# Attention after a mixture of experts: its norm and key norms by chunk, own tokens picked later, unread matmuls behind more key blocks

## The chip, the cores and the metric

The program runs on the 8 cores of one Trainium2 chip, without any exchange between them. Cores 0 to 3 are one die, 4 to 7 the other. The time of a run is that of its slowest core, in device microseconds (us). The engines of a core are TensorE (PE; PEld is its loading of weights), VectorE (DVE), ScalarE (ACT), GpSimd (POOL) and SyncE (SP, which issues most transfers). Each runs its own list of instructions in order, and semaphores tie the lists together.

## The reference, cut to what matters

```python
x = x + mamba(layernorm(x))          # (2, 1024, 128), 4 layers
x = x + experts(layernorm(x))        # 8 experts, all computed, the top 2 weighted
x = x + attention(layernorm(x))
x = x + experts(layernorm(x))

def attention(x):                    # 16 heads of 8, m = 32 random features
    phi = lambda h: concat([cos(h @ rf.T), sin(h @ rf.T)]) * exp(-sum(h * h) / 2) / sqrt(m)
    Q, K, V = heads(x @ wq.T), heads(x @ wk.T), heads(x @ wv.T)
    KV, Z = phi(K).T @ V, sum_over_tokens(phi(K))
    return merge(phi(Q) @ KV / max(phi(Q) @ Z, 1e-6)) @ wo.T
```

## The kernel before

Each batch row of 1024 tokens is held by the four cores of a die. All four compute the state space layers, the first expert layer and the keys and values of the attention for all 1024 tokens; from the attention's queries on, each core goes on with its own 256 tokens only. Features lie on the 128 partitions and tokens along the free dimension, in two chunks of 512 (`CHUNKS` is 2, `T` is 512, `P` is 128, so `PER_CHUNK` is 4 blocks of 128 tokens to a chunk, 8 blocks in all, `TB`).

The first expert layer (`ffn_tensor`, `drain`) walks 16 steps g of (expert, chunk). Step 14 is the last expert on chunk 0, step 15 on chunk 1. For each, PE makes the output in one bank (L431, L434 and at last L438), and `drain` on DVE copies the routing weights out (L651), multiplies the output with them (L655) and adds the product to the tokens x (L661; semaphore `e1.acc` counts these).

The norm ahead of the attention is norm number 2. For each chunk: PE takes the mean (`ln_mean`, L212), DVE subtracts it (`ln_center`, L253), ACT squares (`ln_square`, L242), PE sums the squares by token (`ln_variance`, L185). Then DVE scales the variances (L199), POOL takes the power -1/2 (L205), PE spreads the result over the partitions (`ln_spread`, L192) and DVE multiplies (`ln_scale`, L272). In the kernel before, norm 2 takes both chunks through each of these steps before the next, with one power for both, and starts when step 15 is added.

The attention (`att_tensor`, `att_scalar`, `att_vector`, `att_pool`) projects the keys of a chunk (L747 into a bank, ACT copies to `a_kT` with L832). Its work goes by units u of the feature angles: units 0 to 7 are the key blocks, 8 to 11 are four groups of heads of the queries. For a unit, PE makes the angles (`angles`, L754 for keys and L758 for queries, in one of four banks `f_ps`), ACT the rounded multiples of 2 pi (`multiples`, L841), DVE the remainder in three operations (`reduce`, L886, L889, L892), POOL clips it (L876), ACT takes the sine, the absolute value and the cosine (`sines`, L852, L854, L856), and PE multiplies with the values of that block: 8 matmuls of 36 columns for the sine, 8 for the cosine (`keys`, L787; a float32 matmul stands as two instructions in the trace). The queries' units multiply with the masked sum (`queries`, L800). A core's own tokens are picked from the chunk's four quarters with four DVE operations (`pick`, L1941 and L1944), for the normalized tokens ahead of the keys' squares, and for x behind the last unit. The norms of keys and queries come from squares summed by PE (`norms`, L766), their exponential (L862, which needs another ACT table than the sines) and `scales`, and the values are scaled with them (`values`, L908) before the first key block can be multiplied. `busy` (L382) issues matmuls whose result nobody reads; there are two behind each of units 4 to 7 and one behind each of 8 to 11.

Of the kernel before, what the change touches and what calls it, by code (L numbers as in the profile page):

```python
# [25 lines left out]
P = 128  # L26
# [118 lines left out]
ROOT_OF = {(0, 0): 1, (0, 1): 1, (1, 0): 2, (1, 1): 3, (2, 0): 4, (2, 1): 4, (3, 0): 5}  # L145
# [142 lines left out]
def early_root(dve, s, ln, c):  # L288
    blocks = slice(c * T // P, (c + 1) * T // P)
    dve.wait_ge(s.var, norm_done(EARLY, c))  # L290
    root_input(dve, s.newton, ROOT_OF[EARLY, c] - 1, ln.e[:, blocks], norm_variances(ln, EARLY, c))


def early_power(pool, s, k, ln, c):
    blocks = slice(c * T // P, (c + 1) * T // P)
    root_power(pool, s.newton, ROOT_OF[EARLY, c] - 1, k, ln.e[:, blocks], ln.y[:, blocks], T // P)

# [97 lines left out]
def ffn_tensor(pe, e, s, f, xn, ln_out, ln_count, split, norm=()):  # L395
# [26 lines left out]
    def output(g, with_weights):  # L422
# [5 lines left out]
        for b in range(HB):  # L428
# [5 lines left out]
            pe.matmul(y_ps, f.wl[ex][:, rows[b]], gh[:, b, :], start=False, stop=False)  # L434
        for b in range(HB):
# [255 lines left out]
SCALES_AT = 2  # L691
MASK_AT = TB + GROUPS - 1
# [50 lines left out]
def att_tensor(pe, s, k, a, f, xn, own_xn, ln_out, ln_before, own_ready):  # L743
# [17 lines left out]
    def norms():  # L761

        pe.wait_ge(s.sq, CHUNKS + 1)
        for b in range(NB):
            sq = a.ksq[:, b * P:(b + 1) * P] if b < TB else a.qsq[:, (b - TB) * P:(b - TB + 1) * P]
            mm = pe.matmul(a.o_ps[:, b * HEADS:(b + 1) * HEADS], sq, a.w[:, A_HS:A_HS + HEADS], start=True, stop=True)  # L766
        mm.then_inc(s.nrm_ps, 1)

    def values(c):
        pe.wait_ge(s.qk, CHUNKS + 1)  # L770
# [32 lines left out]

    angles(0)
    pe.wait_ge(own_ready, SHARE)
    pe.wait_ge(s.qk, 1)
    pe.matmul(a.ps[0][:, 0:OWN], a.w[:, 0:P], own_xn[:], start=True, stop=True).then_inc(s.qk_ps, 1)
# [17 lines left out]
    pe.wait_ge(s.oT, 1)  # L825
    pe.matmul(a.ps[1][:, 0:OWN], a.w[:, 3 * P:4 * P], a.oT[:], start=True, stop=True).then_inc(s.fin_ps, 1)


def att_scalar(act, s, k, a):
    for c in range(CHUNKS):  # L830
        act.wait_ge(s.qk_ps, c + 1)
        act.activation(a.kT[:, c * T:(c + 1) * T], a.ps[c][:], ACT.Copy).then_inc(s.qk, 1)  # L832
    act.wait_ge(s.qk_ps, CHUNKS + 1)
    act.activation(a.qT[:], a.ps[0][:, 0:OWN], ACT.Copy).then_inc(s.qk, 1)
# [24 lines left out]
    for u in range(TURNS_AHEAD):  # L859
        multiples(u)  # L860
    act.wait_ge(s.nrm_ps, 1)
    act.activation(a.ex[:], a.o_ps[:, 0:NB * HEADS], ACT.Exp, scale=-0.5).then_inc(s.ex, 1)  # L862
# [16 lines left out]
def att_vector(dve, s, a, x, pick_x, own_ready):  # L879
# [24 lines left out]
    def values(c):  # L904
# [4 lines left out]
                          scale[:, blocks].broadcast_to([P, PER_CHUNK, HEADS, DH]), ALU.mult).then_inc(s.va, 1)  # L909

# [8 lines left out]
    def divide():  # L919
# [3 lines left out]
        dve.wait_ge(s.o_ps, GROUPS)  # L923
        dve.tensor_tensor(on, a.o_ps[:, 0:n * VW].rearrange("p (h v) -> p h v", v=VW),
# [12 lines left out]
    for c in range(CHUNKS):  # L937
# [3 lines left out]
    dve.wait_ge(s.qk, CHUNKS + 1)  # L941
    dve.tensor_tensor(a.qsq[:], a.qT[:], a.qT[:], ALU.mult).then_inc(s.sq, 1)
    for u in range(SCALES_AT):
        reduce(u)
# [645 lines left out]
def build(nc, d):  # L1590
    with ExitStack() as keep:
# [131 lines left out]
        a.w = ab("w", [P, AW])  # L1723
# [18 lines left out]
        a.f_ps = [psum(f"a_f_ps{i}", [P, T], F32, scope) for i in range(F_SLOTS)]  # L1742
# [11 lines left out]
        def _(sp):  # L1754
# [13 lines left out]
            sp.wait_ge(e1.acc, all_tokens.last)  # L1768
# [6 lines left out]
        def _(pe):  # L1775
# [44 lines left out]
            def route_then_output():  # L1820
# [3 lines left out]
            ffn_tensor(pe, all_tokens, e1, f, xn, l.out, norm_done(EARLY, CHUNKS - 1), e1.wl,  # L1824
                       (route_then_output, norm["mean"], norm["var"], norm["spread"]))

            for c in range(CHUNKS):
                pe.wait_ge(e1.acc, all_tokens.last - CHUNKS + c + 1)
                ln_mean(pe, l, k, ln, 2, c, x0)
            ln_tensor(pe, l, k, ln, 2)  # L1830
            att_tensor(pe, at, k, a, f, xn, own_xn, l.out, norm_done(2, -1), io.own)
# [34 lines left out]
        def _(dve):  # L1866
# [20 lines left out]
            def merge(c):  # L1887
# [7 lines left out]
                     "root": lambda: early_root(dve, l, ln, 0),  # L1895
# [15 lines left out]
            early_root(dve, l, ln, 1)  # L1911
# [14 lines left out]
            for g in range(AHEAD, all_tokens.last):  # L1926
                drain(dve, all_tokens, e1, f, x0, g)
# [3 lines left out]
            for c in range(CHUNKS):  # L1931
                ln_center(dve, l, ln, 2, c, x0, xn)
# [119 lines left out]
```

## Time and profile before

| | us |
|---|---|
| median of 3 runs (lowest, highest) | 733.38 (732.62, 733.99) |
| profiled execution, its own time | 732.11 |
| its slowest core, core 4: span from first to last instruction | 730.3 |
| spans of the other cores | 722.7 to 728.4 |
| PE busy (share of core 4's span) | 638.0 (87%) |
| DVE, POOL, ACT busy | 607.3 (83%), 569.8 (78%), 435.8 (60%) |
| mean granted TensorE clock on core 4 | 0.931 |
| transfer of the attention's weights, issue to landing | 3.1 |

The profiled execution took 1.8 us more than the span of its slowest core, and lies 1.27 us below the median of the three runs. The attention with its norm lies between 641 and 697 us of core 4's span, the state space layers and the first experts ahead of it, the second experts behind it.

### The profile page before, as it was taken

Reading aid. Unit: us, or ns where it says so; the run is one execution under the profiler, and the core shown is the slowest. Engines: PE = TensorE matmul, PEld = TensorE weight load, DVE = VectorE, ACT = ScalarE, POOL = GpSimd, SP = SyncE. Lnnn points to the kernel's source line nnn. Section 1 sums busy time; section 2 is a strip of 40 time slices with the busy share of each in tenths; the row PEclk is TensorE's granted clock in tenths of the full one; section 3 lists DMA queues with packets and bytes.
Section 4 is the critical chain, followed back from the end, with each engine's and each line's share of the span. In section 5 each row is a group of like instructions: output and inputs, shape, how many; then the busy total and the mean of one; then the engine's idle time right before and its main releaser. Section 6 shows DMA issues by size and latency. Waiting matters only on the chain. (4 is left out here: it accounts for less than half of the span.)

```text
span 730.3 us, 6790 instructions; the slowest of 8 cores (722.7 to 730.3 us)
## 1 busy us (share of the span) xinstructions
PE 638.0 (87%) x1990; PEld 333.8 (46%) x1990; DVE 607.3 (83%) x662; ACT 435.8 (60%) x698; POOL 569.8 (78%) x274
## 2 busy tenths in 40 slices
PE   7748998997998988999789799864889999989998
PEld 4313334333333433433333333321357777758877
DVE  2279998999999999999999999997866778658546
ACT  1364864684585485577459458434346777719586
POOL 1268999998999999899999999937838898812156
PEclk7977997999999899999999999996999999989999
DMA  6043325223426231431522243321011010000000
GB/s 168 22 145 87 116 62 176 67 86 97 127 85 166 86 104 43 138 102 57 192 72 90 74 150 78 114 58 57 0 58 58 3 56 0 2 31 1 1 1 9
DMA packets 30409, 55.50 MB, mean 76 GB/s; under 512 B 4748, under 2 KB 6156, under 8 KB 30372
## 3 DMA queue, kind: packets, MB, share of 16 engines
q1 hardware_dynamic: 29508, 53.80, 24.4%
q10 hardware_dynamic: 864, 1.26, 0.7%
q8 instruction: 16, 0.26, 0.1%
q14 instruction: 21, 0.17, 0.1%
HBM read 54.39 MB, written 0.66 MB: 75 GB/s over the span
## 5 line engine op out<-in xcount | busy, mean ns | idle before, releaser
L1544 POOL TENSOR_TENSOR m_bx<-m_u,m_bb 128x1024 f32<-128x1024 f32 x128 | 299.4, 2361 | 12.6 <-DVE m_u L1402 8.9
L1309 ACT ACTIVATE m_a_ps<-m_delta,m_aneg 128x512 f32<-128x512 f32 x256 | 172.2, 683 | 137.8 <-DVE m_h L1430 137.4
L1194 PE MATMUL m_y_ps<-m_pd,ident 128*128 128x512 f32 x352 | 177.4, 636 | 0.0
L1430 DVE TENSOR_TENSOR_SCAN m_h<-m_a_ps,m_carry,m_bx 128x512 f32<-128x512 f32 x128 | 157.0, 1268 | 6.1 <-POOL m_bx L1544 4.5
L1430 DVE TENSOR_TENSOR_SCAN m_h<-m_a_ps,m_bx 128x512 f32<-128x512 f32 x128 | 149.3, 1208 | 0.7
L544 POOL TENSOR_TENSOR f_gl<-f_g,f_gh 128x1024 fp32r<-128x1024 f32 (+1 forms) x48 | 103.5, 2171 | 29.9 <-ACT f_gh L522 29.4
L1441 DVE TENSOR_TENSOR m_pd<-m_h,m_c_ps 128x1024 f32<-128x1024 f32 x88 | 107.3, 1220 | 9.7 <-issue 5.1
L1194 PEld LDWEIGHTS m_y_ps<-m_pd,ident 128*128 128x128 f32 x352 | 68.4, 203 | 82.2 <-issue 81.0
L1555 POOL TENSOR_TENSOR m_pq<-m_h,m_cc 128x1024 f32<-128x1024 f32 x40 | 94.3, 2357 | 13.4 <-DVE m_h L1430 13.0
L1194 PE MATMUL m_y_ps<-m_pq,ident 128*128 128x512 f32 x160 | 81.3, 633 | 7.5 <-POOL m_pq L1555 7.5
L1207 PE MATMUL m_c_ps<-m_bc,m_bc_sel 64*128 64x512 f32 x88 | 45.2, 514 | 38.6 <-DVE m_pd L1441 38.6
L517 ACT ACTIVATE f_g<-f_h_ps,f_bias 128x512 f32<-128x512 f32 (+1 forms) x96 | 54.2, 610 | 36.2 <-PE f_h_ps L410 24.4
L1207 PEld LDWEIGHTS m_c_ps<-m_bc,m_bc_sel 64*128 64x128 f32 x88 | 16.6, 189 | 104.0 <-DVE m_pd L1441 70.2
L1141 PE MATMUL banks<-m_hn,m_weff 128*128 128x512 f32 x128 | 59.0, 604 | 1.0 <-DVE m_hn L1374 0.8
L1194 PEld LDWEIGHTS m_y_ps<-m_pq,ident 128*128 128x128 f32 x160 | 31.1, 203 | 46.0 <-issue 38.0
L522 ACT ACTIVATE f_gh<-f_g 128x1024 fp32r<-128x1024 f32 (+1 forms) x48 | 44.1, 919 | 1.5
L655 DVE SCALAR_TENSOR_TENSOR f_part<-f_y_ps,f_bias,f_wb 128x512 f32<-128x512 f32 (+1 forms) x24 | 15.9, 662 | 27.6 <-PE f_y_ps L438 17.6
L205 POOL TENSOR_TENSOR ln_y<-ln_e,minus_half 128x8 f32<-128x8 f32 (+2 forms) x5 | 6.7, 1343 | 38.1 <-DVE ln_e L199 38.1
L434 PE MATMUL f_y_ps<-f_gh,f_wl 128*128 128x512 f32 (+1 forms) x96 | 36.3, 389 | 0.0
L1141 PEld LDWEIGHTS banks<-m_hn,m_weff 128*128 128x128 f32 x128 | 23.0, 189 | 28.2 <-issue 26.2
L408 PE MATMUL f_h_ps<-f_xh,f_wh 128*128 128x512 f32 (+1 forms) x96 | 35.2, 367 | 0.5 <-ACT f_g L517 0.4
L431 PE MATMUL f_y_ps<-f_gh,f_wh 128*128 128x512 f32 (+1 forms) x96 | 34.6, 368 | 0.0
(223 smaller groups left out, 942.0 us busy)
## 6 DMA issues: line engine op xcount, KB each, us to landing
m_bb<-rows SPq DMA_DIRECT2D x128, 256.0 KB, 3.6
m_cc<-rows SPq DMA_DIRECT2D x40, 256.0 KB, 4.8
f_w<-in_ew SPq DMA_DIRECT2D x8, 512.0 KB, 3.3
m_cw<-in_cw SPq DMA_DIRECT2D x3, 512.0 KB, 7.9
m_wp<-in_wp SPq DMA_DIRECT2D x3, 386.5 KB, 7.6
a_w<-in_aw SPq DMA_DIRECT2D x1, 538.0 KB, 3.1
x<-in_x SPq DMA_DIRECT2D x2, 256.0 KB, 7.2
m_cw<-in_cw ACTq DMA_DIRECT2D x1, 512.0 KB, 8.9
```

Of the source, the lines that this page charges most:

```text
L434: pe.matmul(y_ps, f.wl[ex][:, rows[b]], gh[:, b, :], start=False, stop=False)
L517: act.activation(f.g[:, g % 2, b, 0:e.width], f.h_ps[b][:, 0:e.width], ACT.Gelu_apprx_tanh, bias=f.bias[:, ex * BIAS + b:ex * BIAS + b + 1 ...
L522: act.activation(f.gh[:, g % 2, b - 1:b + 1, 0:e.width], f.g[:, g % 2, b - 1:b + 1, 0:e.width], ACT.Copy).then_inc(s.gh, 1)
L544: pool.tensor_tensor(f.gl[:, g % 2, b, 0:e.width], f.g[:, g % 2, b, 0:e.width], f.gh[:, g % 2, b, 0:e.width].bitcast(F32), ALU.subtract).t ...
L1141: mm = pe.matmul(bank[h], m.weff[:, tap, h * P:(h + 1) * P], m.hn[:, c * T + tap:c * T + tap + T], start=(tap == 0), stop=(tap == TAPS - 1))
L1194: mm = pe.matmul(y_ps[:, h, :], k.ident[:], p[:, h, :], start=False, stop=(at == STATES), skip_group_check=True)
L1207: pe.matmul(c_ps[:, i % C_BANKS, :], m.bc_sel[:, STATES + n:STATES + n + 1].broadcast_to([BC_ROWS, P]), m.bc[:, kk % CHUNKS, :], start=Tru ...
L1309: act.activation(a_ps[:, i % A_BANKS, :], m.delta[:, kk % CHUNKS, h, :], ACT.Exp, scale=m.aneg[:, h * STATES + n:h * STATES + n + 1]).then ...
L1430: dve.tensor_tensor_scan(m.h[:, g % H_RING, h, :], a_ps[:, (HALVES * g + h) % A_BANKS, :], m.bx[:, g % BX_RING, h, :], 0.0 if first else m ...
L1441: dve.tensor_tensor(m.pd[:, i % PD_RING], m.h[:, g % H_RING], cb, ALU.mult).then_inc(s.pd, 1)
L1544: pool.tensor_tensor(m.bx[:, g % BX_RING], m.u[:, kk % CHUNKS], bb, ALU.mult).then_inc(s.bx, 1)
L1555: pool.tensor_tensor(m.pq[:, i % PP_RING], m.h[:, g % H_RING], cb, ALU.mult).then_inc(s.pp, 1)
```

## The change

The change alters norm 2 and the attention, and leaves the rest as it is.

- Norm 2 goes by chunk. Chunk 0's mean stands on PE inside the output of step 15 (`between`), ahead of the four L438 matmuls, and its center on DVE ahead of the drain of step 15. Each chunk has its own variance bank, root and power.
- PE takes keys of chunk 0, the angles of block 0, the rest of chunk 1's norm, angles of block 1 and the key norms of chunk 0 ahead of the keys of chunk 1. Values of a chunk wait for that chunk's keys only.
- The own normalized tokens are picked after the values; their projection stands behind key block 2 (`OWN_AT`), their squares' sum behind block 5 (`OWN_NORMS_AT`), and their exponential on ACT behind all sines, with one more DVE scaling (`own_scales`) ahead of the pick of x.
- ACT copies the own projection out behind the sines of unit 2.
- One unread matmul stands behind each of key blocks 0 and 1; those behind blocks 4 to 7 (two each) stay.
- The attention's weights `a.w` lie elsewhere, behind a gap, and are loaded once the first expert step is added instead of the last; the four angle banks are taken in another order.

```diff
-def ffn_tensor(pe, e, s, f, xn, ln_out, ln_count, split, norm=()):
+def ffn_tensor(pe, e, s, f, xn, ln_out, ln_count, split, norm=(), between=None):
...
+        if between and g == e.last - 1:
+            between()
...
+    def project_own():
+
+        pe.wait_ge(own_ready, SHARE)
+        pe.wait_ge(s.va, 1)
+        pe.matmul(a.ps[0][:, 0:OWN], a.w[:, 0:P], own_xn[:], start=True, stop=True).then_inc(s.qk_ps, 1)
...
-    for u in range(1, F_SLOTS):
-        angles(u)
-    norms()
-    for c in range(CHUNKS):
-        values(c)
+    norm["var"](1)
+    project(0)
     angles(0)
...
+    norm["spread"](1)
+    angles(1)
+    norms(0)
+    project(1)
+    values(0)
+    angles(2)
+    norms(1)
+    angles(3)
+    values(1)
     for u in range(UNITS):
         if u + F_SLOTS < UNITS:
             angles(u + F_SLOTS)
         (keys if u < TB else queries)(u)
-        if u >= PER_CHUNK:
+        if u == OWN_AT:
+            project_own()
+        if u == OWN_NORMS_AT:
+            own_norms()
+        if u == PER_CHUNK:
+            pe.wait_ge(s.qk, CHUNKS + 1)
+        if u > OWN_AT + 1:
             busy(pe, f, a.ps[0][:], 2 if u < TB else 1)
+        elif u < OWN_AT:
+            pe.wait_ge(s.va, 1)
+            busy(pe, f, a.ps[0][:], 1)
...
     for u in range(UNITS):
         sines(u)
         if u + TURNS_AHEAD < UNITS:
             multiples(u + TURNS_AHEAD)
+        if u == OWN_AT:
+            own()
+    act.wait_ge(s.nrm_ps, CHUNKS + 1)
+    act.activation(a.ex[:, TB * HEADS:NB * HEADS], a.ps[1][:, 0:OB * HEADS], ACT.Exp, scale=-0.5).then_inc(s.ex, 1)
...
+    squares(0)
+    scale_chunk(1)
+    reduce(0)
+    squares(1)
+    reduce(1)
+    reduce(2)
     scales()
     for c in range(CHUNKS):
         values(c)
-    for u in range(SCALES_AT, UNITS):
+    pick_xn()
+    for u in range(3, UNITS):
         reduce(u)
+        if u == 4:
+            dve.wait_ge(s.qk, CHUNKS + 1)
+            dve.tensor_tensor(a.qsq[:], a.qT[:], a.qT[:], ALU.mult).then_inc(s.sq, 1)
         if u == MASK_AT:
             mask_kv()
+    own_scales()
     pick_x()
...
             for g in range(AHEAD, all_tokens.last):
+                if g == all_tokens.last - 1:
+                    ln_center(dve, l, ln, 2, 0, x0, xn)
                 drain(dve, all_tokens, e1, f, x0, g)
...
-            for c in range(CHUNKS):
-                ln_center(dve, l, ln, 2, c, x0, xn)
-            ln_root(dve, l, ln, 2)
-            ln_scale(dve, l, ln, 2, xn)
+            chunk_root(dve, l, ln, 2, 0)
+            ln_center(dve, l, ln, 2, 1, x0, xn)
+            ln_scale_chunk(dve, l, ln, 2, 0, xn)
+            chunk_root(dve, l, ln, 2, 1)
```

PE's list from the last expert output to the keys of both chunks stood like this before (`ln_ps` are the norm's banks, `banks` the attention's; L747 are the projections of the keys):

```order
L438 MATMUL f_y_ps<-f_gl,f_wh 128x512 x4
L212 MATMUL ln_ps<-x,mean_w 128x512 x2
L185 MATMUL ln_ps<-mean_w,ln_s 128x1 x8
L192 MATMUL ln_ps<-ident,ln_y 128x128 x8
L747 MATMUL banks<-xn,a_w 128x512 x2
L754 MATMUL a_f_ps<-a_w,a_kT 128x512
```

The same stretch of PE's list now, where L441 is the old L438, L753 the projection of the keys, L766 the angles and L777 the key norms:

```order
L212 MATMUL ln_ps<-x,mean_w 128x512
L441 MATMUL f_y_ps<-f_gl,f_wh 128x512 x4
L185 MATMUL ln_ps<-mean_w,ln_s 128x1 x4
L212 MATMUL ln_ps<-x,mean_w 128x512
L192 MATMUL ln_ps<-ident,ln_y 128x128 x4
L185 MATMUL ln_ps<-mean_w,ln_s 128x1 x4
L753 MATMUL banks<-xn,a_w 128x512
L766 MATMUL a_f_ps<-a_w,a_kT 128x512
L192 MATMUL ln_ps<-ident,ln_y 128x128 x4
L766 MATMUL a_f_ps<-a_w,a_kT 128x512
L777 MATMUL a_o_ps<-a_w,a_ksq 128x16 x4
L753 MATMUL banks<-xn,a_w 128x512
```

The mean of chunk 0 moved ahead of the last four output matmuls, and the keys of chunk 1 moved behind two angle units and the key norms of chunk 0.

PE's list at key blocks 3 and 4 before (L787 are the key blocks' matmuls, L382 the unread ones):

```order
L754 MATMUL a_f_ps<-a_w,a_kT 128x512
L787 MATMUL a_kv_ps<-a_va,a_sn 128x36 x4
L787 MATMUL a_kv_ps<-a_va,a_cs 128x36 x4
L758 MATMUL a_f_ps<-a_qT,a_w 128x256
L787 MATMUL a_kv_ps<-a_va,a_sn 128x36 x4
L787 MATMUL a_kv_ps<-a_va,a_cs 128x36 x4
L382 MATMUL banks<-f_wh 128x512 x2
```

And now, from behind key block 1 to the angles behind block 2 (L808 are the key blocks' matmuls, L383 the unread one, L759 the projection of the own tokens):

```order
L383 MATMUL banks<-f_wh 128x512
L766 MATMUL a_f_ps<-a_w,a_kT 128x512
L808 MATMUL a_kv_ps<-a_va,a_sn 128x36 x4
L808 MATMUL a_kv_ps<-a_va,a_cs 128x36 x4
L759 MATMUL banks<-own_xn,a_w 128x256
L766 MATMUL a_f_ps<-a_w,a_kT 128x512
```

Blocks 0 and 1 gained an unread matmul each, and block 2 the projection of the own tokens, which stood ahead of the key blocks before.

DVE's list behind the last unit now (L964 is the masking, L2007 and L2010 the pick of x, L974 the first operation of the division):

```order
L964 TENSOR_TENSOR a_kvm<-a_kv_ps,a_w 128x288
L958 TENSOR_SCALAR a_sc<-a_ex 128x32
L2007 TENSOR_SCALAR own_x<-x,mine 128x256
L2010 SCALAR_TENSOR_TENSOR own_x<-x,mine,own_x 128x256 x3
L974 TENSOR_TENSOR a_on<-a_o_ps,a_sc 128x288
```

The scaling L958, which waits for ACT's last exponential, is new there, and the pick of x is queued behind it.

## Rows read from the trace of the kernel before

**Rows 1.** The chain that ended last, norm and keys, core 4: start, us, what.

```profile
642.64 0.70 DVE x L661
643.39 1.14 PE ln_ps L212 x2
647.46 1.65 POOL ln_y L205
649.15 3.78 PE ln_ps L192 x16
652.94 2.08 PE banks L747 x4
661.47 1.28 ACT L852
```

**Rows 2.** The same chain, key blocks, queries and division.

```profile
662.76 0.63 ACT a_sn L852
664.73 1.08 PE a_kv_ps L787 x8
665.81 0.94 PE a_f_ps L754 x2
666.74 1.71 PE a_kv_ps L787 x16
...
675.96 0.54 PE banks L382 x2
...
679.19 0.43 PE a_f_ps L758 x2
...
684.56 1.08 PE a_o_ps L800 x8
...
689.05 0.47 DVE a_on L924
```

**Rows 3.** Core 4's timeline, last expert to first key block; in brackets the idle time before.

```profile
639.37 1.76 DVE L661 TENSOR_TENSOR x<-x,f_part 128x512 f32<-128x512 f32 x1
641.05 0.68 DVE L651 COPY f_wb<-banks 128x512 f32<-128x512 f32 x1
655.53 1.28 DVE L940 TENSOR_TENSOR a_ksq<-a_kT 128x512 f32<-128x512 f32 x2
661.49 0.40 DVE L900 TENSOR_SCALAR a_sc<-a_ex 128x160 f32<-128x160 f32 x1 [0.39 <-ACT a_ex L862]
662.13 0.69 DVE L908 TENSOR_TENSOR a_va<-banks,a_sc 128x512 f32<-128x512 f32 x1
663.64 0.42 DVE L886 TENSOR_SCALAR a_t<-a_t 128x512 f32<-128x512 f32 x1
663.69 0.98 PE L787 MATMUL a_kv_ps<-a_va,a_sn 128*128 128x36 f32 x8
665.42 0.42 DVE L886 TENSOR_SCALAR a_t<-a_t 128x512 f32<-128x512 f32 x1
```

**Rows 4.** Line L205, one power of 128x4 each: duration ns, least, median, most.

```profile
L205 POOL TENSOR_TENSOR m_y<-m_e,minus_half x6: 1019/1020/1028, 120.3 to 420.9; 128x4 f32<-128x4 f32 x6
```

**Rows 5.** Core 4, one microsecond: stretch, length, busy PE, PEld, DVE, ACT, POOL, PEclk.

```profile
646.00:647.00 1.00, 1.00 (x8) 1.00 (x8) 0.00 (x0) 0.00 (x0) 0.00 (x0) 0.85 0.01 4
```

**Rows 6.** Core 5, two single microseconds from its queries on; columns as in rows 5.

```profile
677.00:678.00 1.00, 1.00 (x8) 1.00 (x8) 0.00 (x0) 0.00 (x0) 0.00 (x0) 0.79 0.00 0
...
684.00:685.00 1.00, 1.00 (x4) 0.56 (x3) 0.25 (x1) 0.00 (x0) 0.00 (x0) 0.80 0.00 0
```

**Rows 7.** Core 5's timeline, two pairs of query matmuls.

```profile
678.88 0.62 PE L800 MATMUL a_o_ps<-a_kvm,a_sn 128*128 128x36 f32 x2
679.31 0.62 PE L800 MATMUL a_o_ps<-a_kvm,a_cs 128*128 128x36 f32 x2
```

**Rows 8.** Core 4's timeline, ACT's last cosine and DVE's pick of x.

```profile
684.80 1.52 DVE L1944 SCALAR_TENSOR_TENSOR own_x<-x,mine,own_x 128x256 f32<-128x256 f32 x3
685.77 0.51 ACT L856 ACTIVATE a_cs<-a_ab,const 128x256 f32<-128x256 f32 x1
```

More of the change, by code:

```diff
@@ L691 @@
 SCALES_AT = 2
+OWN_AT = 2
+OWN_NORMS_AT = 5
 MASK_AT = TB + GROUPS - 1
@@ L759, in angles, with norms, own_norms @@
         mm.then_inc(s.f_ps, 1)
-    def norms():
+    def norms(c):
+        pe.wait_ge(s.sq, c + 1)
+        for b in range(c * PER_CHUNK, (c + 1) * PER_CHUNK):
+            mm = pe.matmul(a.o_ps[:, b * HEADS:(b + 1) * HEADS], a.ksq[:, b * P:(b + 1) * P],
+                           a.w[:, A_HS:A_HS + HEADS], start=True, stop=True)
+        mm.then_inc(s.nrm_ps, 1)
+    def own_norms():
         pe.wait_ge(s.sq, CHUNKS + 1)
-        for b in range(NB):
-            sq = a.ksq[:, b * P:(b + 1) * P] if b < TB else a.qsq[:, (b - TB) * P:(b - TB + 1) * P]
-            mm = pe.matmul(a.o_ps[:, b * HEADS:(b + 1) * HEADS], sq, a.w[:, A_HS:A_HS + HEADS], start=True, stop=True)
+        pe.wait_ge(s.va, CHUNKS)
+        for b in range(OB):
+            mm = pe.matmul(a.ps[1][:, b * HEADS:(b + 1) * HEADS], a.qsq[:, b * P:(b + 1) * P],
+                           a.w[:, A_HS:A_HS + HEADS], start=True, stop=True)
         mm.then_inc(s.nrm_ps, 1)
     def values(c):
-        pe.wait_ge(s.qk, CHUNKS + 1)
+        pe.wait_ge(s.qk, c + 1)
         for b in range(PER_CHUNK):
@@ L825, in att_tensor, with keys, own @@
     pe.wait_ge(s.oT, 1)
+    pe.wait_ge(s.ex, 2)
     pe.matmul(a.ps[1][:, 0:OWN], a.w[:, 3 * P:4 * P], a.oT[:], start=True, stop=True).then_inc(s.fin_ps, 1)
 def att_scalar(act, s, k, a):
-    for c in range(CHUNKS):
+    def keys(c):
         act.wait_ge(s.qk_ps, c + 1)
         act.activation(a.kT[:, c * T:(c + 1) * T], a.ps[c][:], ACT.Copy).then_inc(s.qk, 1)
-    act.wait_ge(s.qk_ps, CHUNKS + 1)
-    act.activation(a.qT[:], a.ps[0][:, 0:OWN], ACT.Copy).then_inc(s.qk, 1)
+    def own():
+        act.wait_ge(s.qk_ps, CHUNKS + 1)
+        act.activation(a.qT[:], a.ps[0][:, 0:OWN], ACT.Copy).then_inc(s.qk, 1)
     def multiples(u):
@@ L857, in sines @@
                        scale=-1.0).then_inc(s.cs, 1)
[L859 to L862, printed above, removed]
+    keys(0)
+    multiples(0)
+    keys(1)
+    multiples(1)
+    multiples(2)
+    act.wait_ge(s.nrm_ps, CHUNKS)
+    act.activation(a.ex[:, 0:TB * HEADS], a.o_ps[:, 0:TB * HEADS], ACT.Exp, scale=-0.5).then_inc(s.ex, 1)
     for u in range(UNITS):
@@ L934, in divide, with squares @@
                           ALU.mult).then_inc(s.od, 1)
-    for c in range(CHUNKS):
+    def squares(c):
         dve.wait_ge(s.qk, c + 1)
@@ L1741, in build @@
         a.oT = ab("oT", [P, OWN])
-        a.f_ps = [psum(f"a_f_ps{i}", [P, T], F32, scope) for i in range(F_SLOTS)]
+        ab("gap", [P, AW])
+        a.w = ab("w", [P, AW])
+        f_ps = [psum(f"a_f_ps{i}", [P, T], F32, scope) for i in range(F_SLOTS)]
+        a.f_ps = [f_ps[i] for i in (0, 2, 3, 1)]
         a.kv_ps = psum("a_kv_ps", [P, T], F32, scope)
@@ L1822, in route_then_output, with second_mean @@
                 last_output()
-            ffn_tensor(pe, all_tokens, e1, f, xn, l.out, norm_done(EARLY, CHUNKS - 1), e1.wl,
-                       (route_then_output, norm["mean"], norm["var"], norm["spread"]))
-            for c in range(CHUNKS):
+            def second_mean(c):
                 pe.wait_ge(e1.acc, all_tokens.last - CHUNKS + c + 1)
                 ln_mean(pe, l, k, ln, 2, c, x0)
-            ln_tensor(pe, l, k, ln, 2)
-            att_tensor(pe, at, k, a, f, xn, own_xn, l.out, norm_done(2, -1), io.own)
+            ffn_tensor(pe, all_tokens, e1, f, xn, l.out, norm_done(EARLY, CHUNKS - 1), e1.wl,
+                       (route_then_output, norm["mean"], norm["var"], norm["spread"]), lambda: second_mean(0))
+            ln_variance(pe, l, k, ln, 2, 0)
+            second_mean(1)
+            ln_spread(pe, l, k, ln, 2, 0)
+            att_tensor(pe, at, k, a, f, xn, own_xn, l.out, norm_done(2, -1), io.own,
+                       {"var": lambda c: ln_variance(pe, l, k, ln, 2, c),
+                        "spread": lambda c: ln_spread(pe, l, k, ln, 2, c)})
             spare = a.f_ps[1][:]
```

57 lines of the change are left out of this document (29 added, 28 removed).

## The prediction

> **What bounds the kernel now.** I read the spans and clocks of the cores first: core 4 is the slowest, and the change touches only its stretch from 641 to 697 us. Then I read the chain that ended last in that stretch, then the timeline around each piece of it that the diff moves, then the granted clock by the microsecond.
>
> The chain is serial up to the first key block. The last sum of the experts ends at 643.34 (642.64 and 0.70), both means, centers and variances follow, one power for both chunks runs from 647.46 to 649.11, both spreads take 3.78, and the keys' projections start at about 652.9 [rows 1]. The first key block starts at 663.69 [rows 3]. From there on PE never waits: a block is 0.94 of angles and 1.71 of multiplying, 2.65 together, and the queries' part begins at 684.56 and ends in the division at 689.05 [rows 2]. ACT, which makes the sines, ends at 686.28 (685.77 and 0.51), ahead of PE [rows 8]. So PE bounds the key blocks, and every matmul added there is paid for.
>
> The clock matters as much. At 646 us the mean granted clock is 0.85, so it fell from 2.4 to 1.2 GHz at about 646.7 [rows 5]; before that PE had been waiting for center, squares and the last sum by turns. On core 5 it fell a second time inside the queries, at 677.6, while PE counts as busy all the time but with nothing except 36-column matmuls and a few wide ones, and was back only at 684.4 [rows 6]. At 1.2 GHz two such matmuls take 0.43 (678.88 to 679.31) [rows 7], against 16 in 1.71, that is 0.21 for two, at 2.4 GHz [rows 2].
>
> **A, chunk 0's early norm, up to the first key block.** Step 14's addition ends at 641.13 [rows 3]. Chunk 0's mean takes 1.14 from there [rows 1], so its center begins at 642.3 and, at the 0.70 of an addition of that shape, ends at 643.0. The drain of step 15 is queued behind that center on DVE. It took 2.29 from its copy (641.05) to the end of its addition (643.34) [rows 1, 3]; it will end at 645.3, which is 2.0 late, and chunk 1's mean and chunk 0's root wait for it. The root I take at no more than the 0.40 of L900 [rows 3], the power of 128x4 at 1.02 [rows 4]: done at 646.7 instead of 649.1. Half the spread is 1.9 as it ran at 1.2 GHz, or 0.95 at 2.4. A scaling of 0.69 follows, and the keys of chunk 0 start at 648.4 to 649.3, 3.6 to 4.5 earlier than before.
>
> But the first key block needs values scaled by norms that need chunk 1, since the exponential waits for both chunks. On PE the keys of chunk 1 now stand behind chunk 0's projection (1.04, half of 2.08), its copy (about 0.65, near the 0.63 of an ACT pass of that width), angles 0.94, a spread 0.95, angles 0.94 and key norms (8 matmuls of 0.107): 5.4 at 2.4 GHz [rows 1, 2]. At 1.2 GHz projection, angles and spread double, 3.7 more. Keys of chunk 1 start at 653.8 or at 658.4. Behind them come projection 1.04, copy 0.65, square 0.64 (half of 1.28), two reductions of 1.78 (663.64 to 665.42), then 1.33 from the scales to the end of the first values (661.49 to 662.82) [rows 1, 3]: 7.2, plus 0.4 for eight hand-overs of 0.05 as from 643.34 to 643.39. The first key block starts at 661.4 or 666.0, against 663.69: A is -2.3 to +2.3. The head start is mostly spent waiting for chunk 1, whose own norm begins 2.0 late. I take +2.3, since the PE pieces between 641 and 647 are again means and one-column variances with waits between them, the work during which the clock fell before.
>
> **B, the key blocks.** Added on PE inside the loop: two unread matmuls of 0.27 (half of 0.54), the own projection 0.43 (as angles of 256 columns), four norm matmuls of 0.107: 1.40 [rows 2]. Outside the loop they cost nothing that counted; here nothing hides them. The new wait is on ACT: the copy of the own projection stands ahead of the sines of unit 3, and waits for key block 2 to end. Behind it ACT needs the copy (0.4 to 0.65) and 1.97 from sine to the cosine's matmuls (662.76 to 664.73) [rows 2], 2.4 to 2.6; PE has only 0.94 and 0.86 to do meanwhile and idles 0.6 to 0.8. DVE's square and reductions behind wait too, but are needed later. B is +2.1.
>
> **C, behind the sines.** ACT's last exponential needs its table back: 1.28 [rows 1], then about 0.3, then DVE's own scaling (at most 0.40) and the pick of x, 2.0 (three operations in 1.52) [rows 8], which was hidden before and is now queued behind that wait. From 686.28 this makes 690.3, against the division's 689.05: up to +1.2; nothing where the queries end later by that much. The table load that stood later, ahead of the second experts, falls away and was hidden.
>
> For such a switch of tables the Trainium skill, ScalarE: Activation LUTs, section What ACT_TABLE_LOAD costs, counts a drain beside the load, 2.66 together. The load row here shows 1.28, from 661.47 to 662.75, and the next sine starts at 662.76 [rows 1, 2], so the trace does not agree; by the page C would be up to +2.6 and the sum below 1.4 higher.
>
> **Costs of nothing.** The weights' transfer moves to a time when the queue's last expert loads are done and PE needs it 40 us later; the new bank order changes no duration. If the cover were gone, it would be the transfer's 3.1 us to landing (table above).
>
> **D, the clock in the key blocks.** Around the first key block PE now idles about 1.3 us for the values, then has 36-column matmuls only, then one unread matmul; around block 3 it waits for ACT again. Before, it entered the blocks from norms, values and angles without a gap. This resembles core 5's queries, with less on PE. I take it that the clock falls there. Within the blocks nothing is dense: 16 thin matmuls to one pair of angles, so I expect it to stay down. The price, from below: 6.8 us at half, as on core 5 (677.6 to 684.4), which loses 3.4 [rows 6]. From above: seven blocks of 2.65 and the 4.49 of queries and unread work at twice their time, 23.0 [rows 2]. A fall at block 3 gives four blocks and the queries, 15. I take the middle of the ends, 13.2, which is near that last one.
>
> **The sum.** The profiled execution took 732.1. With A +2.3, B +2.1, C 0 (slow queries hide it) and D +13.2: 749.7, forecast 750. The profiled execution lies 1.3 below the median of the three runs; I leave that inside the range. About 0.2% (1.5 us) is what a measurement of this kernel can tell from no change.
>
> **Rivals.**
> - The clock holds in the key blocks, thanks to the unread matmuls. Then A, B and C alone count: 732.1 with -2.3 + 2.1 to +2.3 + 2.1 + 1.2, so 731.9 to 737.7. For it: before, the clock held on core 4 through all key blocks. Against it: the gap at block 0 is new. The Trainium skill, TensorE: Matmul & The Clock Gate, section Why this matters for your kernels, ties a drop in mid-kernel to idle gaps between bursts of matmuls; by that this rival would hold, as no long gap is left. Core 5's fall while PE was busy for 1.00 of the microsecond [rows 6] speaks against reading it so.
> - Faster: the whole head start of chunk 0, 4.5, reaches the first key block, because DVE's reductions and chunk 1's keys turn out to be covered. 732.1 - 4.5 + 2.1 = 729.7. It decides from a gain in A of 3.6 on (1.5 and B's 2.1), that is a first key block at 660.1 or earlier. Against it stand the two rows of reductions, 3.6 in sequence on DVE.
> - The change does not do what it says: chunk 0's early mean only delays step 15 by 2.0, and what is won on power and spread is lost again; with B hidden behind ACT the time is 732 to 734.
>
> **How the numbers follow.** The clock falls in the key blocks: 0.58, from 739.9 (D 3.4) to 759.5 (D 23.0), all slower. It holds: 0.24; of its span up to 734.9 I give 0.10 to no change and 0.14 to slower. Faster rival: 0.13. No effect: 0.05, no change. So faster 0.13, within 0.2% 0.15, slower 0.72. The range is 732.5 to 759: it leaves out the faster rival and a little at each end. The likeliest case's own range is 739.9 to 759.5.
>
> **What would show it.** Right: step 15's addition ends 2 us later; keys of chunk 0 start near 649, those of chunk 1 near 654 to 658; the first key block at 661 to 666; PE idle ahead of it and ahead of block 3's matmuls, the latter behind ACT's copy of the own projection; a granted clock of 0.5 for many microseconds of the key blocks; 36-column matmuls at 0.21 each. Wrong: a clock of 1.00 from 654 to 690; a first key block at 660 or sooner; a division that follows the last query matmul without the pick of x in between, at full clock.

## The result and the profile after

The changed kernel takes 757.09 us (median of 4 runs, 755.42 to 760.57) against 733.68 for the kernel before on the same chip (median of 4 too): 1.034 times as long, 95% interval 1.030 to 1.038. The forecast was 750, with a range of 732.5 to 759. Ratios here and below leave out executions in which one die took longer at a lower clock or that lay well above the fastest of their kernel, and two kernels that had almost none besides have no ratio.

The profiled execution took 755.42. The spans and clocks of three of its cores come first (core, span, mean granted clock):

```profile
core 0: 753.2 us, clock 0.900
...
core 5: 740.3 us, clock 0.922
core 6: 738.7 us, clock 0.915
```

The cores fall into two classes: 0 to 4 and 7, and the shorter 5 and 6. Core 0 is the slowest. DVE's timeline there, at the last two expert steps (start, length, operation, in brackets the idle time ahead):

```profile
635.66 1.78 DVE L664 TENSOR_TENSOR x<-x,f_part 128x512 f32<-128x512 f32 x1
638.66 0.69 DVE L253 TENSOR_TENSOR xn<-x,ln_ps 128x512 f32<-128x512 f32 x1 [1.22 <-PE ln_ps L212]
639.27 0.68 DVE L654 COPY f_wb<-banks 128x512 f32<-128x512 f32 x1
639.99 0.75 DVE L658 SCALAR_TENSOR_TENSOR f_part<-f_y_ps,f_bias,f_wb 128x512 f32<-128x512 f32 x1
640.77 0.69 DVE L664 TENSOR_TENSOR x<-x,f_part 128x512 f32<-128x512 f32 x1
```

Step 14's addition ends at 637.44 and step 15's at 641.46, 4.02 later. Before it was 2.21 [rows 3, 1]. The early center stands between the two, and step 15 is 1.8 late. Next, the chain that ended last on core 0:

```profile
642.68 1.78 PE ln_ps L192 x8
644.47 1.54 PE ln_ps L185 x8
646.01 1.93 PE banks L753 x2
...
654.55 0.97 PE banks L753 x2
...
661.90 2.27 PE a_kv_ps L808 x16
664.17 0.58 PE banks L383
664.75 1.71 PE a_f_ps L766 x2
666.46 3.26 PE a_kv_ps L808 x16
...
698.46 3.26 PE a_kv_ps L808 x16
...
710.68 2.71 PE banks L383 x6
```

The 16 matmuls of a key block took 1.71 before [rows 2] and take 3.26 from the second block to the last; an unread one takes 0.58, where two took 0.54. The granted clock says why. Core 0's windows (stretch, length, busy PE, PEld, DVE, ACT, POOL, then PEclk):

```profile
660.00:662.00 2.00, 0.85 (x3) 0.13 (x2) 1.97 (x5) 1.99 (x3) 0.61 (x1) 1.00 0.00 0
662.00:664.00 2.00, 2.00 (x17) 2.00 (x17) 1.89 (x5) 1.97 (x5) 0.00 (x0) 0.88 0.03 8
664.00:690.00 26.00, 26.00 (x95) 21.93 (x96) 12.45 (x23) 15.19 (x27) 3.97 (x7) 0.50 0.00 1
690.00:714.00 24.00, 24.00 (x93) 21.76 (x93) 6.05 (x16) 7.16 (x17) 0.80 (x2) 0.50 0.00 0
```

PE stands still for 1.15 ahead of the first key block (0.85 busy of 2.00). In the next two microseconds the clock drops from 2.4 to 1.2 GHz, and stays there for 51, through all key blocks and queries, while PE counts as busy without a break. Core 5 goes another way, although it waits just as long. The first matmuls of the first key block on core 0 and on core 5:

```profile
661.90 1.05 PE L808 MATMUL a_kv_ps<-a_va,a_sn 128*128 128x36 f32 x8 [1.15 <-DVE a_va L952]
...
658.24 1.05 PE L808 MATMUL a_kv_ps<-a_va,a_sn 128*128 128x36 f32 x8 [1.15 <-DVE a_va L952]
```

Core 5's timeline at key block 3, and its windows:

```profile
665.83 0.68 PE L759 MATMUL banks<-own_xn,a_w 128*128 128x256 f32 x2
...
666.35 1.02 PE L766 MATMUL a_f_ps<-a_w,a_kT 128*128 128x512 f32 x2
666.55 0.38 ACT L870 ACTIVATE a_qT<-banks 128x256 f32<-128x256 f32 x1 [2.12 <-PE banks L759]
...
667.50 0.97 PEld L808 LDWEIGHTS a_kv_ps<-a_va,a_sn 128*128 128x128 f32 x8 [0.96 <-ACT a_sn L888]
...
668.77 1.08 PE L808 MATMUL a_kv_ps<-a_va,a_cs 128*128 128x36 f32 x8 [0.19 <-ACT a_cs L892]
```

```profile
659.00:664.00 5.00, 5.00 (x33) 4.09 (x33) 4.76 (x9) 4.93 (x10) 0.72 (x1) 1.00 0.01 3
664.00:672.00 8.00, 7.67 (x55) 6.42 (x53) 4.76 (x9) 5.81 (x11) 1.55 (x3) 1.00 0.00 0
672.00:674.00 2.00, 2.00 (x9) 1.64 (x8) 1.93 (x4) 1.97 (x5) 0.29 (x1) 0.55 0.00 0
674.00:702.00 28.00, 27.95 (x109) 25.28 (x109) 8.27 (x23) 11.10 (x24) 2.21 (x5) 0.50 0.00 1
```

Here the first key block passes at full clock. ACT's copy of the own projection waits for key block 2, and the sines of unit 3 start behind it. The 0.96 is idle time of PE's weight loader; PE itself is idle for 0.33 of the eight microseconds (7.67 busy of 8.00). The sine's matmuls start 1.15 behind the angles and the cosine's 1.27 behind those, against 0.86 and 0.81 at block 2, so block 3 is 0.75 late. The clock falls at 672.2, for 30.7. The two classes differ already in the norm: the six cores lose the clock there for 10.2 (on core 0 from 643.0 to 653.3), and cores 5 and 6 keep it. Core 0's window there and core 5's:

```profile
643.00:653.00 10.00, 9.31 (x29) 6.23 (x28) 2.48 (x5) 1.91 (x3) 1.01 (x1) 0.50 0.00 1
...
643.00:658.00 15.00, 13.03 (x70) 8.81 (x70) 9.97 (x18) 7.41 (x11) 2.96 (x4) 1.00 0.00 1
```

In the table the slowest core before (4) stands against the slowest after (0), read from the end of step 14's addition on:

| stretch | before | after | longer by |
|---|---|---|---|
| step 14's addition to first key block | 22.56 | 24.46 | 1.90 |
| first key block to last key matmul's end | 20.33 | 39.81 | 19.48 |
| to the division | 5.04 | 9.00 | 3.96 |
| to the second experts' router | 8.30 | 9.58 | 1.28 |
| to the end | 30.8 | 30.8 | 0 |

This is 26.6 in all. The span grew by 22.9 only: core 0 reached this stage at 637.44, core 4 before at 641.13. Step 14's addition ends between 631.0 and 641.1 on the cores before, and between 627.2 and 637.8 after; of what lies ahead of it the change moves only the transfer of the attention's weights, so this difference is taken as chance and not as a gain.

### The profile page after: what moved, and what is told of

Same layout as the page of the kernel before. It is cut to its first block and busy times, and to the rows that moved or that the text cites. A ratio compares the mean times of both kernels' runs of the same rounds, so it can differ in the third digit from the quotient of the medians.

```text
span 753.2 us, 6801 instructions; the slowest of 8 cores (738.7 to 753.2 us)
## 1 busy us (share of the span) xinstructions
PE 661.8 (88%) x1992; PEld 354.9 (47%) x1992; DVE 607.3 (81%) x664; ACT 435.9 (58%) x699; POOL 569.9 (76%) x275
## 5 line engine op out<-in xcount | busy, mean ns | idle before, releaser
L205 POOL TENSOR_TENSOR ln_y<-ln_e,minus_half 128x4 f32<-128x4 f32 (+2 forms) x6 | 7.1, 1181 | 46.4 <-DVE ln_e L199 46.4
L919 POOL TENSOR_SCALAR a_r<-a_r 128x512 f32<-128x512 f32 (+1 forms) x12 | 6.7, 560 | 46.7 <-DVE a_r L935 46.7
```

## The experiments

Theory T1: the clock falls in the key blocks, at a wait of PE, and the half clock is nearly the whole loss. Rival A: the early mean is the loss. Rival B: the work added to the loop. Rival C: the waits for the own tokens on ACT and DVE. Every run below computes the same result as the changed kernel; what is added anywhere are unread matmuls and waits.

The distances in this section run from the end of step 15's addition, core by core; "the end" is that of DVE's last operation. For comparison, the division came 45.7 to 46.8 behind it before, and the end 84.8 to 87.4; in the changed kernel 69.3 and 109.6 to 109.8 on the six cores, 55.4 to 55.5 and 95.3 to 96.3 on the other two.

**fill_first: fill the wait.**

```diff
+    busy(pe, f, a.kv_ps[:], 4)
     for u in range(UNITS):
         if u + F_SLOTS < UNITS:
             angles(u + F_SLOTS)
```

> Four unread matmuls are added ahead of the first key block, in the 1.15 us in which TensorE waits for the first scaled values on core 0 of the changed kernel; they lie there at 0.27 each. Theory T1 (the clock falls in the key blocks, at this wait, and the half clock there is nearly the whole loss): on the six cores that fell at 663.5 the clock holds there; it may still fall later, as on cores 5 and 6 of the changed kernel, which fell at 672.2 behind the wait for the copy of the own projection and ended 13 and 15 us sooner than core 0. The time comes to 738 to 750. Rival B (the matmuls added in the loop are the loss): no faster, 757 to 758. Rival A (the norm of chunk 0 taken early, with its delay of the last addition of the experts): 757.

Measured: 742.07 us, 1.014 (1.008 to 1.020) of before. Core 0's PE timeline and windows there:

```profile
662.61 1.17 PE L383 MATMUL a_kv_ps<-f_wh 128*128 128x512 f32 x4
663.62 1.02 PE L766 MATMUL a_f_ps<-a_w,a_kT 128*128 128x512 f32 x2
664.87 1.05 PE L808 MATMUL a_kv_ps<-a_va,a_sn 128*128 128x36 f32 x8 [0.23 <-DVE a_va L953]
```

```profile
665.00:667.00 2.00, 2.00 (x17) 1.98 (x18) 1.89 (x5) 1.98 (x4) 0.00 (x0) 1.00 0.00 0
667.00:688.00 21.00, 20.60 (x143) 17.60 (x141) 15.08 (x30) 18.59 (x37) 4.75 (x9) 1.00 0.00 1
```

The wait shrank to 0.23, the first key block stands where it stood (20.43 behind the addition, against 20.44), and the clock holds at 1.00 on core 0: key blocks 22.47 in place of 39.81, end at 87.9. Six cores do this. The two that kept their clock in the norm (2 and 4) fall behind block 3, as cores 5 and 6 of the changed kernel did. More matmuls made the kernel 2% faster (1.034 to 1.014), so B is not the main loss.

**copy_late, and both together with two more edits (fill_loop).** The copy on ACT:

```diff
-        if u == OWN_AT:
+        if u == OWN_AT + 1:
             own()
```

> Only ScalarE's copy of the own projection is moved, from ahead of the sines of unit 4 to behind them by one unit, so TensorE finds the sines of unit 3 ready. T1: the six cores that fall at the first key block do so as before, and since TensorE is never out of work at half clock the time stays at 755 to 758; cores 5 and 6 alone fall later or not at all. Rival C (the waits for the own tokens on ScalarE and VectorE are the loss): faster by 3 or more, under 754.

Measured: 1.033 (1.024 to 1.041). Cores 0, 4, 6 and 7 fall at the first key block as in the changed kernel (division at 69.3 to 69.5). The other four keep the clock to the end: division at 43.7, end at 82.9. With this wait all eight cores that kept the clock in the norm fell behind block 3 (two in the changed kernel, two in fill_first, four in fill_thin below); without it none of these four did. So the wait is a second cause of a fall, but not by itself: fill_first's other six cores have it too and hold. C is not the main loss. fill_loop adds to fill_first and this edit more unread matmuls behind the first key blocks:

```diff
         elif u < OWN_AT:
             pe.wait_ge(s.va, 1)
-            busy(pe, f, a.ps[0][:], 1)
+            busy(pe, f, a.ps[0][:], 2)
+        else:
+            pe.wait_ge(s.va, CHUNKS)
+            busy(pe, f, a.ps[1][:], 2)
```

> As fill_first, and two more edits: two unread matmuls behind each of the first four key blocks (the changed kernel has one behind blocks 0 and 1, none behind 2 and 3), and ScalarE's copy of the own projection behind the sines of unit 3, so that TensorE does not wait for it. T1: the clock holds through all key blocks on all cores; first key block to division takes about 27.5 (25.4 before, six added unread matmuls of 0.27 and the own matmuls), and the time is 733 to 738. Rival B: six more matmuls in the loop make it slower than the changed kernel, 757 to 760. Rival A: 757.

Measured: 732.69, 1.004 (1.000 to 1.008). No core falls in the key blocks or the queries, which take 22.9 and 5.7. The whole loss but 0.4% is gone with ten matmuls more and one copy moved. The cores still differ: end at 88.0 to 88.2 where the clock fell in the norm (five cores, for 10.2 to 10.3), 84.2 on two where it did not, 85.8 on one with a short fall.

**mean_after: chunk 0's mean and center behind the last output again.**

```diff
-                       (route_then_output, norm["mean"], norm["var"], norm["spread"]), lambda: second_mean(0))
+                       (route_then_output, norm["mean"], norm["var"], norm["spread"]))
+            second_mean(0)
+            second_mean(1)
             ln_variance(pe, l, k, ln, 2, 0)
-            second_mean(1)
...
-                if g == all_tokens.last - 1:
-                    ln_center(dve, l, ln, 2, 0, x0, xn)
...
-            chunk_root(dve, l, ln, 2, 0)
+            ln_center(dve, l, ln, 2, 0, x0, xn)
             ln_center(dve, l, ln, 2, 1, x0, xn)
+            chunk_root(dve, l, ln, 2, 0)
```

> The mean and the center of chunk 0 go back behind the last output of the experts; all else is as in the changed kernel. T1 and the sum's term A: the last addition of the experts ends about 2 sooner, the keys of both chunks move by -2 to +1, and the clock falls at the first key block all the same: 753 to 758. Rival A (the early mean is the loss): 735 to 745.

Measured: 1.031 (1.022 to 1.040). Step 15 is on time again, but the first key block comes 21.3 to 22.9 behind it, so nothing is gained, and the clock falls at the first key block on cores 3, 4, 5 and 7. The other four hold it through the key blocks (22.5), with the same wait of 1.15 and after a fall in the norm, and lose it in the queries (end at 92.2 to 93.2). A falls.

**before_gap: the kernel before, with a wait and nothing else.**

```diff
         if u == 0:
             pe.wait_ge(s.ones, 1)
+            pe.wait_ge(s.sn, 2)
```

> The kernel before, with one added wait: TensorE starts the first key block only when the sines of unit 1 are there (665.77 on core 4 before, against 663.69). This is 2.1 of standing still, and no matmul is added. T1: the clock falls in the key blocks as in the changed kernel and stays at half for many microseconds; the time is 740 to 756. Rival (the loss of the changed kernel is in its own matmuls, waits and order, not in a clock that falls at a gap): 733, the 2.1 alone.

Measured: 1.027 (1.019 to 1.034). Core 0's timeline and windows:

```profile
655.23 1.02 PE L754 MATMUL a_f_ps<-a_w,a_kT 128*128 128x512 f32 x2
658.27 1.05 PE L788 MATMUL a_kv_ps<-a_va,a_sn 128*128 128x36 f32 x8 [2.01 <-ACT a_sn L853]
```

```profile
657.00:659.00 2.00, 0.73 (x7) 0.76 (x7) 1.90 (x4) 1.97 (x5) 0.72 (x1) 1.00 0.00 0
659.00:661.00 2.00, 2.00 (x12) 1.93 (x12) 1.61 (x3) 2.00 (x4) 0.61 (x1) 0.66 0.00 0
661.00:684.00 23.00, 23.00 (x87) 19.42 (x85) 8.78 (x17) 12.14 (x22) 2.88 (x6) 0.50 0.00 1
684.00:707.00 23.00, 23.00 (x90) 21.12 (x90) 5.88 (x15) 5.96 (x15) 1.17 (x3) 0.50 0.00 0
```

A wait of 2.01 makes the old kernel lose nearly as much as the whole change does (end at 109.0 to 109.3, against 109.6). All eight cores fall at the first key block and stay at half for 47.8. The key blocks take 36.4 to 37.4 in place of 20.3. None of the change's matmuls, copies or orders is in this kernel, so the loss needs none of them.

**fill_thin: fill the wait with ten matmuls of 36 columns.**

```diff
+    for _ in range(10):
+        pe.matmul(a.kv_ps[:, 0:HG * VW], f.wh[0][:, 0:P], f.wh[0][:, 0:HG * VW], start=True, stop=True)
     for u in range(UNITS):
```

> As fill_first, but what fills the wait ahead of the first key block is ten unread matmuls of 36 columns, the kind that the key blocks are made of, in place of four of 512 columns. TensorE then is busy in nearly the whole wait. If the clock falls because TensorE stands still there: it holds, as in fill_first, 738 to 745. If it falls because there is too little wide work around the first key block, standing still or not: the six cores fall as in the changed kernel, 754 to 760.

Measured: 1.015 (1.007 to 1.023) of before, as fill_first. Core 2's timeline and window:

```profile
649.51 1.27 PE L838 MATMUL a_kv_ps<-f_wh 128*128 128x36 f32 x10
650.63 1.10 PE L766 MATMUL a_f_ps<-a_w,a_kT 128*128 128x512 f32 x2
651.77 1.05 PE L808 MATMUL a_kv_ps<-a_va,a_sn 128*128 128x36 f32 x8
```

```profile
653.00:674.00 21.00, 20.68 (x148) 18.08 (x146) 15.12 (x30) 18.58 (x37) 4.39 (x8) 1.00 0.00 1
```

Cores 2 and 7, which had lost the clock in the norm as the six cores did, keep it in the key blocks. Thin work did here, on two cores, what four wide matmuls did, so at this place it is the standing still that counts, not the lack of wide work. It does not count alone, though. In the changed kernel, copy_late and no_unread (below) the same 1.15 stands ahead of the first key block; the clock fell there on all 13 cores that had lost it in the norm, and on none of the nine that had not. No run fills the norm and leaves this wait in, so what the earlier fall does to the later one is open.

**no_unread: the change without its two unread matmuls.** The `elif u < OWN_AT` branch is left out.

> The changed kernel without the two unread matmuls that it adds behind key blocks 0 and 1. T1: they come behind the gap and hold nothing; on the cores that fall at the first key block the time falls by the 1.1 that they take at half clock (0.54 each), 755 to 757. Rival B: that, and nothing else, too; if they held the clock in part, slower, 758 to 762.

Measured: 753.22 to 768.36 without a ratio, so the time decides nothing. In the profile cores 3, 5 and 6 fall at the first key block without the two, as six cores did with them. But on them the clock comes back once, for 3.4 to 3.5, after 13.7, and the end is at 105.9 and not 109.6. Cores 2, 4 and 7 keep the clock at both waits, the one of block 3 too, where the changed kernel's two such cores lost it. What the two matmuls change is more than the 1.1 that they take; why is open.

**Fillers in the norm too: hold, hold_loop.** To fill_first and copy_late, hold adds six unread matmuls in the norm's waits; hold_loop adds to hold two behind each of blocks 2 and 3.

```diff
+            busy(pe, f, a.kv_ps[:], 2)
             ln_variance(pe, l, k, ln, 2, 0)
+            busy(pe, f, a.kv_ps[:], 1)
             second_mean(1)
...
+    busy(pe, f, a.kv_ps[:], 1)
     norm["var"](1)
     project(0)
+    busy(pe, f, a.kv_ps[:], 2)
     angles(0)
```

> The changed kernel with the four unread matmuls ahead of the first key block, the late copy of the own projection, and six more unread matmuls in TensorE's waits inside the norm (two ahead of chunk 0's variance, where it waited 0.51 on core 5 of the changed kernel, one of 0.40 ahead of chunk 1's mean, one of 0.34 ahead of chunk 1's variance, two of 0.69 behind chunk 0's key projection). T1, carried on to the norm: the clock falls neither in the norm nor in the key blocks on any core; every core goes like cores 1, 2, 3 and 5 of the run of the late copy, which needed 82.9 from the last addition of the experts to the end, where before needs 84.8 to 87.4. With that addition some 2 later than before, the time is 1 to 4 below before: 727 to 731. Rival: the fillers cost what they hold, or the clock falls elsewhere: 732 to 736.

Measured: no core falls in the norm, the first key block comes at 16.4 on all eight, and six end at 82.7, as expected of all; cores 4 and 6 fall behind block 3 and end at 95.7, against T1, with no wait for the copy left there. The profiled execution took 742.49, and there is no ratio. Core 4's windows:

```profile
658.00:671.00 13.00, 12.77 (x88) 10.56 (x86) 9.67 (x19) 12.12 (x22) 2.14 (x4) 1.00 0.01 1
671.00:673.00 2.00, 2.00 (x11) 1.90 (x11) 1.91 (x4) 1.97 (x5) 0.73 (x1) 0.58 0.00 0
673.00:701.00 28.00, 28.00 (x109) 25.30 (x108) 8.74 (x23) 11.25 (x25) 2.22 (x5) 0.50 0.00 1
```

> As hold, where six cores needed 82.7 from the last addition of the experts to the end and two fell behind key block 3; now with two unread matmuls behind each of key blocks 2 and 3, which had none. T1: no core falls, neither in the norm nor in the key blocks; 83.5 from the last addition to the end on all cores, and the time is 0.1 to 0.5 per cent below before. Rival: a fall somewhere else, the time within 0.3 per cent of before or above.

Measured: 1.002 (0.997 to 1.008) of before, not to be told from it. No core falls in the norm or the key blocks; five end at 83.7, and three fall in the queries instead and end at 85.5 to 87.2. T1's "no core falls" missed by that.

**The kernel before with fillers: before_fill, before_hold, before_best.** before_fill has ten in the norm, before_hold thirteen and a second one behind each part of the queries; before_best has these and one behind each of blocks 0 and 1, two behind 2 and 3. The edits of before_best:

```diff
             for c in range(CHUNKS):
                 pe.wait_ge(e1.acc, all_tokens.last - CHUNKS + c + 1)
                 ln_mean(pe, l, k, ln, 2, c, x0)
-            ln_tensor(pe, l, k, ln, 2)
+                busy(pe, f, a.kv_ps[:], 3 if c == 0 else 1)
+            ln_variance(pe, l, k, ln, 2, 0)
+            busy(pe, f, a.kv_ps[:], 2)
+            ln_variance(pe, l, k, ln, 2, 1)
+            busy(pe, f, a.kv_ps[:], 7)
+            for c in range(CHUNKS):
+                ln_spread(pe, l, k, ln, 2, c)
...
-        if u >= PER_CHUNK:
-            busy(pe, f, a.ps[0][:], 2 if u < TB else 1)
+        if u < PER_CHUNK:
+            pe.wait_ge(s.va, CHUNKS)
+        busy(pe, f, a.ps[0][:], 1 if u < 2 else 2)
```

> The kernel before, with ten unread matmuls in the waits of its norm (two ahead of chunk 1's mean, one ahead of chunk 1's variance, seven in the wait of 1.98 for the power). Every core of the kernel before is at half clock for 6.83 in its norm. T1: the clock holds there, the spreads take 1.9 and not 3.78 and the time falls by 2 to 3.5 against before: 727.5 to 729. If the fall in the norm does not come from what TensorE does there, no change: 731. The first key block starts near 17 behind the last addition of the experts and not at 20.35.

Measured: 0.996 (0.989 to 1.004), unclear. Four cores keep the clock in the norm, and their first key block comes at 18.4, not 17; all four then fall in the queries and end at 85.4. The other four fall for 3.4 in the norm and end at 83.9 to 84.1.

> The kernel before with thirteen unread matmuls in its norm (three and one behind the means, two between the variances, seven in the wait for the power) and two instead of one behind each part of the queries. T1: the clock never falls between the experts' last addition and the division; from that addition to the end some 83 (84.8 to 87.4 before), and with the addition 1.8 earlier than in the changed kernel this is the fastest of all: 0.3 to 0.8 per cent below before. If the order of the changed kernel is worth something once the clock holds, hold_loop is faster than this one.

Measured: 1.020 (1.013 to 1.027), slower, against T1's number. The norm holds on all cores, three end at 83.6, and five fall in the key blocks and end at 97.4. Core 3's windows:

```profile
660.00:672.00 12.00, 11.94 (x86) 10.14 (x84) 10.56 (x17) 11.84 (x22) 3.18 (x5) 1.00 0.00 0
672.00:674.00 2.00, 2.00 (x10) 1.72 (x10) 1.90 (x5) 1.97 (x5) 0.24 (x1) 0.65 0.03 8
674.00:703.00 29.00, 28.95 (x111) 25.89 (x109) 7.80 (x20) 9.36 (x22) 1.97 (x5) 0.50 0.00 0
```

PE waits for 0.06 in the 12 us ahead of this fall. Standing still is not needed here: blocks 0 to 3 have no unread matmul in this kernel, and the fall comes at the end of block 4, as the loop's first unread ones start (672.49).

> The kernel before with the thirteen unread matmuls in its norm and the two behind each part of the queries, and now also one behind each of key blocks 0 and 1 and two behind each of 2 and 3: with the norm at full clock, five of eight cores had fallen in the key blocks, which have no unread matmul there. T1: with dense work in all of the stretch no core falls anywhere between the experts' last addition and the division; 83.6 plus 1.4 for the added six, 85.0 on all cores (84.8 to 87.4 before, mixed), so the slowest core gains 0 to 2 and the time is from 0.3 per cent below before to the same. Rival: a fall moves on to another place, and the time is above before by 1 per cent or more.

Measured: 730.25 against 731.04, 0.998 (0.9965 to 1.0000). All eight cores end at 85.0, the very figure expected. Core 0's windows from the norm to the last query:

```profile
642.00:648.00 6.00, 5.75 (x30) 3.85 (x29) 2.39 (x6) 0.57 (x1) 1.64 (x1) 1.00 0.01 1
648.00:657.00 9.00, 9.00 (x49) 6.28 (x49) 8.04 (x16) 6.62 (x11) 1.33 (x2) 1.00 0.01 2
657.00:679.00 22.00, 21.94 (x157) 19.50 (x156) 16.52 (x32) 20.41 (x40) 5.13 (x10) 1.00 0.00 1
679.00:686.00 7.00, 7.00 (x47) 5.94 (x45) 3.37 (x9) 1.95 (x6) 0.28 (x1) 1.00 0.00 0
```

It is the one version whose interval does not reach above the kernel before, by 0.2%, which is the edge of what can be told. The order of the change makes step 15 late, so they are compared from step 14's addition on: before_best needs 2.2 and 85.0, that is 87.2; the five cores of hold_loop that hold need 4.02 and 83.7, that is 87.7. Once the clock holds, the new order gains nothing here.

## Why the prediction was right, and where its size was off

**A** was taken at +2.3 between two bounds; 1.90 was measured, 22.56 to 24.46. Both bounds were there: cores 5 and 6, which kept the clock in the norm, have the first key block 20.4 behind step 14's addition, 2.1 sooner than before. Step 15 was to be 2.0 late and is 1.8 late. The keys of chunk 0 were to start 7.3 to 8.2 behind step 14's addition, and start at 8.4 on core 0 and 7.6 on core 5. Those of chunk 1 start 17.0 behind it on core 0 and 12.9 on core 5, against 17.3 and 12.7. (The four pieces that double at half clock add up to 3.87 and not 3.7, so the upper bound should have been +2.5.)

**B** was taken at +2.1. At full clock fill_first runs the same loop in 22.47, against 20.33: 2.14. The wait ahead of block 3 was to cost 0.6 to 0.8; on core 5 block 3 is 0.75 late, and copy_late, without the wait, takes 21.56 on the cores that hold the clock, 0.91 less than fill_first. On the six cores at half clock it does not exist, since ACT keeps ahead of a slower PE.

**C** was taken at 0, hidden by slow queries, with up to 1.2 at full clock. On core 0 PE works without a break to the last query, so it was hidden; at full clock fill_first shows 5.85 from the last key matmul to the division in place of 5.04, so 0.8.

The Trainium skill, ScalarE: Activation LUTs, section What ACT_TABLE_LOAD costs, would make C dearer by a drain beside the load. The trace after does not agree either: on core 0 the last cosine ends at 703.08, the load for the own exponential starts at 703.10 and takes 1.28, and its pass starts at 704.39.

**D is the step that was mis-sized.** The fall, its place (the first key block on most cores, block 3 on the others) and its stay to the end of the queries came as written. But 13.2 was taken as the middle between 3.4 and 23.0, and the runs show 17.3 in the key blocks (39.81 against fill_first's 22.47), 4.0 up to the division (9.00 against 5.04, as C cost nothing there) and 1.3 behind it, up to the router, which the prediction did not count: 22.6, close to its upper price. The middle was the wrong choice for a time that the slowest of eight cores sets. A fall behind block 3 costs 9 less (79.9 from the first key block to the end on core 5, 89.2 on core 0), but one core that falls at block 0 decides, and six did. With D at 22.6 the sum would have been 759.1. The profiled execution took 755.42, because core 0 reached the stage 3.7 sooner than core 4 had before; this cause lies outside the stage, and by it the forecast of 750 came nearer than its sum deserved. That is luck; without it the time would have stood at the upper end of the range, 759.

**The rivals.** "The clock holds thanks to the unread matmuls" fell: on the six cores they stand behind the wait, and the clock fell ahead of them (663.5 on core 0, where the first one starts at 663.98). Its price held, though: fill_loop, where the clock is held with ten matmuls more and the copy moved, measures 1.004 of before, and the rival's 731.9 to 737.7 are 1.000 to 1.008 of 732.1. "Faster" would have needed a first key block 3.6 sooner; it came 1.9 later. "No effect" fell with the time.

Against the rival the prediction held that core 5 before lost its clock while PE was busy [rows 6]. The Trainium skill, TensorE: Matmul & The Clock Gate, section Why this matters for your kernels, ties such a drop to idle gaps between bursts of matmuls. The runs go both ways: before_gap and fill_thin agree with it at the first key block, where the clock fell at a gap of 2.01 on all eight cores and ten thin matmuls in the gap of 1.15 kept it; before_hold's fall, behind 12 us with 0.06 of waiting, does not, nor do the nine cores that kept the clock at a gap of 1.15.

## What to carry to other kernels

Look for the place where TensorE stands still ahead of a long run of thin matmuls: here a gap of 1 to 2 us cost some 20 us behind it on most cores, and four unread matmuls in the gap kept the clock there. Look as well at what the clock did ahead of it: a core that had kept it through the norm did not lose it at this gap. Price a clock fall by its whole stay, and for the worst core, since identical cores fall at different places and the slowest sets the time. Fillers at one place move the fall to the next bare stretch, so fill all of it or measure every core: seventeen in the norm and the queries made the old kernel 2% slower, and with six more in the key blocks it was as fast as without any, or 0.2% faster.

## What the runs showed of the hardware that was not expected

- One wait of 2.01 us on PE put the clock at half for 47.8 us on all eight cores (before_gap), with PE busy throughout. Nothing in the key blocks brought it back; it came back 2.8 to 4.7 us behind the division.
- Ten matmuls of 36 columns in the wait kept the clock as four of 512 columns did (fill_thin, fill_first). Which property of the work counts is open: blocks made of the same thin matmuls and one pair of angles lost it without any wait (before_hold, 672.6).
- Cores with the same program and the same distances between instructions fell on some and not on others: in copy_late four lost the clock in the norm and four did not, and only those that lost it there fell again at the first key block. With copy_late, the changed kernel and no_unread together, a wait of 1.15 took the clock on 13 of 13 cores that had lost it in the norm and on none of nine that had not. An earlier fall does not settle it either: in mean_after all eight cores fell in the norm, and four of them held at the same wait.
